# Order of the token-form products in chunk 0, place of chunk 1's W2 split, and engine of the second norm of tiles 9 to 15

## The diff under test

`form_mm(4)` and `rest_mm(3)` go behind the first scale's sum, `form_mm(5)` comes after the second one's, and the later form products are put behind other hidden tiles of `start`. ScalarE's copies of them move in its list. The W2 split of chunk 1, four high parts on ScalarE and four low parts on VectorE, moves from the end of chunk 0 into the first group of chunk 1. The second norm of tiles 9 to 15 is issued on GpSimd (as `tensor_scalar`, in step `LAG_NORM`, after that step's `ratio`) instead of VectorE. The renamed semaphore is left out.

```diff
@@ -499,6 +499,12 @@
                 nc.gpsimd.tensor_tensor(rows_of(yT[:, g], j), padded(eav, j)[:, :, 1:SEG], rows_of(ek, j),
                                         ALU.mult).then_inc(y_done, 1)
 
+            def second_norm(t):
+                pool.wait_ge(rs2_ready, t + 1)
+                wait(pool, x2T_ready, t - 1)
+                nc.gpsimd.tensor_scalar(x2n[:, t % 2, :], xa[:, t, :], nm[:, t:t + 1], rs2[:, t:t + 1],
+                                        ALU.add, ALU.mult).then_inc(x2n_pool, 1)
+
             def second_shift(t):
                 pool.wait_ge(rs2_ready, t + 1)
                 nc.gpsimd.tensor_tensor(nmr2[:, t:t + 1], nm[:, t:t + 1], rs2[:, t:t + 1],
@@ -533,6 +539,9 @@
                 t = at(s, LAG_RESIDUAL)
                 if t is not None and t < ACT_NORMS:
                     second_shift(t)
+                t = at(s, LAG_NORM)
+                if t is not None and t >= ACT_NORMS:
+                    second_norm(t)
 
             def weight_forms(c):
 
@@ -707,12 +716,7 @@
             form_low(1)
             act.wait_ge(l_ready, TOPK)
             nc.scalar.activation(lexp[:, :, :], lsel[:, :, :], ACT.Exp, scale=1.0 / X_SCALE).then_inc(lexp_ready, 1)
-            form_low(2)
-            form_high(4)
-            form_low(3)
             nc.scalar.preload_act_table(ACT.Gelu_apprx_tanh)
-            form_high(5)
-            form_low(4)
 
             def high_w1(par, f):
                 nc.scalar.activation(w1h[:, par, :, f * P:(f + 1) * P], stage1[:, :, f * P:(f + 1) * P],
@@ -765,13 +769,17 @@
                     act.wait_ge(sc_ready, f + 1)
                     high_w1(0, f)
                     if f == 0:
+                        form_low(2)
+                        form_high(4)
+                        form_high(5)
+                    if f == 1:
+                        form_low(3)
+                    if f == 2:
+                        form_low(4)
                         form_low(5)
+                    if f == 3:
                         form_high(6)
-                    if f == 1:
-                        form_low(6)
                         form_high(7)
-                    if f == 3:
-                        form_low(7)
                 act.wait_ge(bias_ready, 1)
                 for f in range(FT):
                     act.wait_ge(gsc_ready, f + 1)
@@ -780,6 +788,9 @@
                     act.wait_ge(sc_ready, HID + 1)
                     act.wait_ge(g_ready, f + 1)
                     high_hidden(0, 0, f)
+                    if f == 1:
+                        form_low(6)
+                        form_low(7)
                 act.wait_ge(sc_ready, W2 + 1)
                 for f in range(FT):
                     high_w2(0, f)
@@ -794,8 +805,6 @@
                     if n >= 3:
                         act.wait_ge(s_ready, n - 2)
                     high_part(1, n)
-                for f in range(FT):
-                    high_w2(1, f)
                 high_tokens(1)
                 up(0, 0, 3)
 
@@ -824,6 +833,9 @@
                 act.wait_ge(p5_mm, g + 1)
                 nc.scalar.activation(g32[:, 1, :], psP3, ACT.Copy).then_inc(p5_kept, 1)
                 prepared = not (isinstance(c, int) and c == NCH - 1)
+                if first and where == 0:
+                    for f in range(FT):
+                        high_w2(1, f)
                 if prepared and where == 2:
                     act.wait_ge(sc_ready, c + 1 + NS)
                     act.wait_ge(s_ready, c * 4 + 1)
@@ -916,12 +928,6 @@
                 dve.wait_ge(x1_ready, t + 1)
                 nc.vector.tensor_scalar(nm[:, t:t + 1], sm[:, t:t + 1], -1.0 / C, None, ALU.mult).then_inc(nm_ready, 1)
 
-            def second_norm(t):
-                dve.wait_ge(rs2_ready, t + 1)
-                wait(dve, x2T_ready, t - 1)
-                nc.vector.tensor_scalar(x2n[:, t % 2, :], xa[:, t, :], nm[:, t:t + 1], rs2[:, t:t + 1],
-                                        ALU.add, ALU.mult).then_inc(x2n_dve, 1)
-
             def low(t):
                 dve.wait_ge(xh_ready, t + 1)
                 nc.vector.scalar_tensor_tensor(xl[:, :, t * P:(t + 1) * P],
@@ -987,8 +993,6 @@
                     minus_second_mean(t)
                 if u is not None:
                     terms(u)
-                if at(s, LAG_NORM) is not None and at(s, LAG_NORM) >= ACT_NORMS:
-                    second_norm(at(s, LAG_NORM))
                 if n < TILES:
                     aggregate(n)
                 if at(s, LAG_LOW) is not None:
@@ -1262,8 +1266,6 @@
                 for n in range(5, WP):
                     low_part(1, 1, n)
                 collect(0, 0, 1, 3)
-                for f in range(FT):
-                    low_w2(1, 1, f)
                 low_tokens(1)
                 up(0, 0, 3)
 
@@ -1291,6 +1293,9 @@
                         low_part(c + 1, 1 - par, n)
                 begin_down(cd, pd, nd)
                 collect(cd, pd, nd, 0)
+                if first and where == 0:
+                    for f in range(FT):
+                        low_w2(1, 1, f)
                 if prepared and where == 2:
                     for n in range(3):
                         low_part(c + 1, 1 - par, n)
@@ -1457,8 +1462,6 @@
                 form_mm(3)
                 rest_mm(1)
                 rest_mm(2)
-                form_mm(4)
-                rest_mm(3)
 
             def sum_one(col):
                 pe.wait_ge(q_ready, col + 1)
@@ -1491,9 +1494,10 @@
 
                 early_forms()
                 sum_one(0)
+                form_mm(4)
+                rest_mm(3)
+                sum_one(1)
                 form_mm(5)
-                rest_mm(4)
-                sum_one(1)
                 for f in range(FT):
                     pe.wait_ge(w1h_ready, f + 1)
                     for k in range(CT):
@@ -1508,12 +1512,13 @@
                                                 start=False, stop=(k == CT - 1))
                     last.then_inc(up_mm, 1)
                     if f == 0:
+                        rest_mm(4)
                         rest_mm(5)
+                    if f == 1:
                         form_mm(6)
-                    if f == 1:
-                        rest_mm(6)
                         form_mm(7)
                     if f == 2:
+                        rest_mm(6)
                         rest_mm(7)
                 sum_one(W2)
```

More of the change, by code:

```diff
@@ L271, in wkv_moe_kernel @@
         nmr2_ready = sem("nmr2_ready")
-        x2n_dve = sem("x2n_dve")
+        x2n_pool = sem("x2n_pool")
         x2n_act = sem("x2n_act")
@@ L344, in wait_x2n @@
             else:
-                eng.wait_ge(x2n_dve, t - ACT_NORMS + 1)
+                eng.wait_ge(x2n_pool, t - ACT_NORMS + 1)
         def y_bank(t):
```

## What the kernel has to compute

```python
def reference(x, ctx_2048, time_decay, time_first, gate_w, w1, b1, w2, b2):
    # _layernorm without gain or bias, eps 1e-5; x and ctx (8, 256, 512) float32
    x = x + wkv(time_decay, time_first, _layernorm(x), ctx_2048)
    x = x + ffn(_layernorm(x), gate_w, w1, b1, w2, b2)
    return x

def wkv(time_decay, time_first, k, v):        # a scan over the 256 positions
    w, u = -jnp.exp(time_decay), time_first
    def step(carry, kv_t):
        aa, bb, pp = carry
        kt, vt = kv_t
        q = jnp.maximum(pp, u + kt)
        e1, e2 = jnp.exp(pp - q), jnp.exp(u + kt - q)
        y_t = (e1 * aa + e2 * vt) / (e1 * bb + e2)
        ...   # state for the next position: the same with pp + w and kt
        return new_carry, y_t
    ...

def ffn(hidden_states, gate_w, w1, b1, w2, b2):   # E = 8 experts, d 512, dff 2048
    x = hidden_states.reshape(-1, d)              # 2048 tokens
    router_logits = x @ gate_w.T
    _, sel = jax.lax.top_k(router_logits.sum(axis=0), 2)   # two experts for all tokens
    rw = jax.nn.softmax(router_logits[:, sel], axis=1)
    h = jax.nn.gelu(jnp.einsum('nd,kdf->knf', x, w1[sel]) + b1[sel][:, None, :])
    y = jnp.einsum('knf,kfd->knd', h, w2[sel]) + b2[sel][:, None, :]
    return jnp.einsum('nk,knd->nd', rw, y)
```

## Baseline

| | us |
|---|---|
| time, median of 3 runs | 779.31 |
| lowest, highest | 778.97, 779.93 |
| profiled execution's own time | 777.06 |
| its span | 775.3 |
| TensorE busy in the span | 703.4 (91%) |
| VectorE busy | 507.0 (65%) |
| ScalarE busy | 391.1 (50%) |
| GpSimd busy | 114.1 (15%) |

### One profiled run, no edit

How to read it: one execution, slowest core, us unless ns; L and a number is a source line. 1 busy time by engine, 2 the same in 40 slices (tenths; PEclk the granted TensorE clock), 3 DMA queues, 4 the chain that set the end, 5 groups by cost and what they waited for, 6 DMA issues and landing times.

```text
span 775.3 us, 9755 instructions
## 1 busy us (share of the span) xinstructions
PE 703.4 (91%) x3362; PEld 341.4 (44%) x3362; DVE 507.0 (65%) x818; ACT 391.1 (50%) x632; POOL 114.1 (15%) x115
## 2 busy tenths in 40 slices
PE   3356567897999999999999999999999999999998
PEld 2345453343444444444444444444444444444443
DVE  6999985689855675467546754675467546544443
ACT  4679865546335644564456445644564446444430
POOL 2455520097300020002000200020002000000000
PEclk9556769999999999999999999999999999999999
DMA  9300004110300020002000200020002000000112
GB/s 317 120 1 0 1 1 136 55 55 0 109 1 1 21 88 1 0 15 95 1 0 6 104 0 1 5 105 0 0 2 107 0 0 0 1 0 1 55 61 103
DMA packets 17108, 30.44 MB, mean 39 GB/s; under 512 B 800, under 2 KB 2984, under 8 KB 17072
## 3 DMA queue, kind: packets, MB, share of 16 engines
q1 hardware_dynamic: 16896, 29.89, 11.2%
q10 hardware_dynamic: 176, 0.09, 0.0%
HBM read 25.78 MB, written 4.19 MB: 39 GB/s over the span
## 4 chain that ended last, share of the span: by engine, by line
PE 75%; DVE 1%; issue 0%; DVEq 0%
PE ps L1532 14%; PE ps L1534 14%; PE ps L1533 14%; PE ps L1558 11%; PE ps L1562 11%; PE ps L1560 11%; PE ps L1475 0%; PE ps L1476 0%; PE ps L1477 0%; DVE arena_y L1094 0%; DVE xa L1226 0%; DVE xa L1209 0%; PE ps L1419 0%; DVEq L1224 0%
## 5 line engine op out<-in xcount | busy, mean ns | idle before, releaser
L1532 PE MATMUL ps<-arena_y,arena_v 128*128 128x512 f16 x512 | 194.7, 380 | 5.5 <-DVE xa L1226 5.5
L1533 PE MATMUL ps<-arena_y,arena_v 128*128 128x512 f16 x512 | 194.6, 380 | 0.0
L1534 PE MATMUL ps<-arena_y,arena_v 128*128 128x512 f16 x512 | 194.6, 380 | 0.0
L1274 DVE SCALAR_TENSOR_TENSOR arena_v<-arena_t,scale,arena_v 128x512 f16<-128x512 f32 x112 | 85.9, 767 | 119.3 <-ACT arena_v L810 119.3
L1226 DVE SCALAR_TENSOR_TENSOR xa<-ps,rwd,xa 128x512 f32<-128x512 f32 x128 | 95.7, 748 | 69.8 <-PE ps L1534 69.3
L806 ACT ACTIVATE arena_t<-arena_t,bias,gsc 128x512 f32<-128x512 f32 x84 | 67.9, 808 | 98.2 <-DVE arena_t L1307 52.9
L810 ACT ACTIVATE arena_v<-arena_t,scale 128x512 f16<-128x512 f32 x112 | 80.8, 722 | 5.1
L1532 PEld LDWEIGHTS ps<-arena_y,arena_v 128*128 128x128 f16 x512 | 50.2, 98 | 67.3 <-DVE xa L1226 6.5
L1534 PEld LDWEIGHTS ps<-arena_y,arena_v 128*128 128x128 f16 x512 | 50.2, 98 | 60.8 <-issue 0.8
L1533 PEld LDWEIGHTS ps<-arena_y,arena_v 128*128 128x128 f16 x512 | 50.2, 98 | 60.3 <-issue 0.6
L541 POOL TENSOR_TENSOR arena_s<-stage 128x512 f32<-128x512 f32 x7 | 9.3, 1332 | 326.3 <-DMA stage<-in_L_ffn_w_dram 326.3
(11 more groups left out here) (212 smaller groups left out, 1145.7 us busy)
## 6 DMA issues: line engine op xcount, KB each, us to landing
stage<-in_L_ffn_w_dram SPq DMA_DIRECT2D x15, 1024.0 KB, 5.3
arena_v<-in_ctx_dram SPq DMA_DIRECT2D x4, 1024.0 KB, 14.4
out_dram<-xa SPq DMA_DIRECT2D x16, 256.0 KB, 2.0
xa<-in_x_dram SPq DMA_DIRECT2D x3, 1024.0 KB, 12.7
xa<-in_x_dram SPq DMA_DIRECT2D x4, 256.0 KB, 4.4
stage<-in_L_ffn_w_dram SPq DMA_DIRECT2D x4, 256.0 KB, 3.4
b2b<-in_L_ffn_b_dram SPq DMA_DIRECT2D x2, 256.0 KB, 6.9
b1rows<-in_L_ffn_b_dram ACTq DMA_DIRECT2D x1, 64.0 KB
```

Of the source, the lines that this page charges most:

```text
L1274: nc.vector.scalar_tensor_tensor(hl[:, n, f, :], g32[:, slot, :], scale[:, par, HID:HID + 1], hh[:, n, f, :], ALU.mult, ALU.subtract).then ...
L1532: nc.tensor.matmul(psB[t], hid_h, w2h[:, par, f, :], start=(f == 0), stop=False)
L1533: nc.tensor.matmul(psB[t], hid_h, w2l[:, par, f, :], start=False, stop=False)
L1534: last = nc.tensor.matmul(psB[t], hid_l, w2h[:, par, f, :], start=False, stop=(f == FT - 1))
```

## A guess before measuring

It took TensorE to set the end from the head of chunk 0 on. From 779.3 us it took 7.2 us of waits and added 0.4 us for tile 9: 772.5 us, given as 772.4, range 770.3 to 774.8.

## Measured

Run time went down by 1.2%.

| | before | after |
|---|---|---|
| time, median, us | 779.62 (4 runs) | 768.66 (4 runs) |
| lowest, highest | 778.97, 780.06 | 766.51, 771.43 |
| profiled execution's own time | 777.06 | 766.94 |
| its span | 775.3 | 765.1 |
| TensorE / VectorE / GpSimd busy | 703.4 / 507.0 / 114.1 | 701.5 / 503.3 / 119.1 |

The ratio is 0.988 with a 95% interval of 0.9851 to 0.9909: faster by 7.1 to 11.6 us. The forecast of 772.4 us and its range, 770.3 to 774.8, lie above the measured median. The forecast gain was 6.9 us, from a time before of 779.3; the measured one is 11.0.

The account below looks back on a forecast made before the run.

Parts of the forecast that it names:

- the ring between ScalarE's copies and TensorE's rest products: Head of chunk 0: a copy idles 3.66 us for TensorE's rest product, ahead of the W1 part TensorE misses for 1.30 us.
- a loss of 0.4 us for the norm: First stage: with the second norm on GpSimd, only tile 9 queues behind a ratio and may cost 0.4 us.
- nothing for the clock: Whole kernel: the sum 779.3 - 7.2 + 0.4 = 772.5 us holds no term for the clock.
- 4.9 + 1.6 + 0.7 = 7.2 us go: Head of chunk 0: TensorE's waits for W1 high parts (4.9 us) and for sums (1.6 and 0.7 us) all go.
- the 0.7 us of small waits: Head of chunk 0: TensorE's waits for sums behind VectorE's bounds, the 0.7 us beside the 1.6, go too.
- VectorE's late collections, taken to stay whole: Near 190 us: TensorE's wait of 3.9 us stays, as VectorE's backlog stands ahead of the moved W2 split.
- moving the W2 split of chunk 1 gives and costs nothing: Chunk 1: the split lies in a group with spare time on both engines, so it gives and costs nothing.
- GpSimd's longer norm hides: First stage: the norm costs GpSimd about 0.77 us, hidden as the transposition waits 1.14 us for the previous tile's low part.
- all behind moves with TensorE: Behind the head of chunk 0: everything is paced from TensorE and moves with it.

## Review

### Why the forecast had the main cause right and missed three terms of the sum

The main cause is the ring between ScalarE's copies and TensorE's rest products in the head of chunk 0: ScalarE's list held a copy that needed a later rest product ahead of the next high part of W1 that TensorE needed first. TensorE, which sets the end from there on, waited 4.9 us in three places for W1's high parts and 1.6 us for a sum. With only the form products and their copies moved, the kernel took 769.26 us against 778.55, a ratio of 0.9883 (0.9866 to 0.9900); these waits were gone, and from the router's total (the `ones` product on the logits, which ends the first stage) to the first products of chunk 1 with `wfh` it took 82.29 us in place of 90.80. The whole change gives 0.9880 (0.9851 to 0.9909), 768.66 us against 779.62. The forecast took 7.2 us for these waits, a loss of 0.4 us for the norm and nothing for the clock: 772.5 us, given as 772.4. Below, a matmul of 512 columns is called slow where it ran at half clock: it then follows the last by 0.43 us instead of 0.22.

Point by point:

- The forecast said that ScalarE's list holds the W1 part behind a copy that waits for TensorE, and that 4.9 + 1.6 + 0.7 = 7.2 us go. That is right in its mechanism and too small in its size. The first two went in full; of the 0.7 us of small waits 0.6 stayed, since TensorE still comes to those sums before VectorE has its bound. VectorE's late collections, taken to stay whole, went from 5.5 to 5.0 us, with the form products moved alone too; why is open. Together 6.5 + 0.1 + 0.5 = 7.1 us of idle time. But a stop costs TensorE more than its idle time in the profile: matmuls in a row start 0.22 us apart, and idle time is counted only from 0.38 us behind the last start, so each stop takes 0.16 us more (at one wait shown as 1.30 us the starts on both sides lie 1.68 us apart). Five stops are gone, which is 0.8 us that the forecast left out.
- It said that moving the W2 split of chunk 1 gives and costs nothing: right. With the split put back in chunk 0 the kernel took 769.73 us, a ratio of 0.9879, against 0.9880, and from the router's total on the traces of the two differ by slow matmuls alone.
- It said that the transposition waits 1.14 us for the low part of the tile before, so that GpSimd's longer norm hides, and that tile 9 costs 0.4 us: wrong. The norm moved alone gave 0.9979 (0.9963 to 0.9994), a gain of 0.5 to 2.9 us. From the residual ahead of the first moved norm (98.23 us before, 97.61 after) to the router's total (116.76 us before, 115.20 after) it takes 17.6 to 17.8 us in the four traces with the norm on GpSimd and 18.3 to 18.5 in the four without, 0.8 us more in the mean. That wait was no slack: the low part came late because the norm of the next tile stood in front of it in VectorE's list. VectorE in the kernel before:

```profile
108.29 0.55 DVE L922 TENSOR_SCALAR arena_s<-xa,nm,rs 128x512 f32<-128x512 f32 x1
108.75 0.68 DVE L927 SCALAR_TENSOR_TENSOR xl<-ps,xh 128x512 f16<-128x512 f32 x1
109.36 0.17 DVE L933 TENSOR_REDUCE logits<-ps 128x8 f32<-128x24 f32 x1
```

VectorE had no idle time from 104 to 111 us, and the transpositions started every 1.96 us (107.56 to 113.44, three steps). After, GpSimd and TensorE:

```profile
109.74 0.77 POOL L505 TENSOR_SCALAR arena_s<-xa,nm,rs 128x512 f32<-128x512 f32 x1 [0.98 <-ACT rs L656]
...
110.56 0.66 PE L1382 MATMUL ps<-ident,arena_s 128*128 128x128 f32 x4 [0.90 <-POOL arena_s L505]
...
112.31 0.66 PE L1382 MATMUL ps<-ident,arena_s 128*128 128x128 f32 x4 [0.90 <-POOL arena_s L505]
```

A norm of 0.77 us instead of 0.55 us, and yet the last two steps are 1.75 us each (108.81 to 110.56 to 112.31): it left the list that set the pace, and VectorE now has idle time in this stretch (0.43 us ahead of 105.09, 0.26 us ahead of 110.16). Tile 9 did queue behind a ratio (a wait of 1.13 us at 100.59), and from that same residual its transposition came 0.9 us later than before (2.98 us against 2.09), not 0.4; the following tiles made it up.

- It said that all behind moves with TensorE: right, for from chunk 1 to the end both traces take 567.7 us. But the sum put the clock at nothing, without a reason. Behind the wait of 3.90 us for a collection seven matmuls were slow, 7 x 0.21 = 1.5 us; behind the 3.74 us of the kernel after none was. TensorE's timeline before and after:

```profile
191.88 0.61 PE L1532 MATMUL ps<-arena_y,arena_v 128*128 128x512 f16 x1 [3.90 <-DVE xa L1226]
192.28 0.63 PE L1533 MATMUL ps<-arena_y,arena_v 128*128 128x512 f16 x1
192.71 0.63 PE L1534 MATMUL ps<-arena_y,arena_v 128*128 128x512 f16 x1
```

```profile
183.18 0.39 PE L1537 MATMUL ps<-arena_y,arena_v 128*128 128x512 f16 x1 [3.74 <-DVE xa L1230]
183.41 0.38 PE L1538 MATMUL ps<-arena_y,arena_v 128*128 128x512 f16 x1
```

This is not a property that the change gave the kernel: with the W2 split put back and the wait at 3.75 us, twelve matmuls were slow, though TensorE's list is the same. So it differs from execution to execution. With products put into the waits of the kernel before, in the head and here, the time fell to a ratio of 0.9968 (0.9957 to 0.9980), and the 12 runs lay within 1.7 us, where 23 of the kernel before lay within 3.7 us. Such stretches add 1.6 to 3.3 us to the time of the kernel before, and probably make much of its scatter. The page "TensorE: Matmul & The Clock Gate" of the Trainium skill, in its Part 1, says of the slow matmuls at a kernel's start that their number differs between runs of one kernel. Inside this kernel, behind waits of 3.74 to 3.92 us, six traces had 0, 0, 7, 7, 8 and 12, which agrees.

The two spans differ by 10.2 us, and the traces give all of it. Ahead of the router's total it is 1.6 us, of which 0.6 was already there at 94 us, before the norm acts, and 0.9 came while the norm did. Between it and chunk 1 it is 8.6 us: 7.1 of idle time, 0.8 for the five stops, 1.5 of half clock behind the long wait, less 0.8 because nine matmuls right behind the router's total were slow and not five. The 0.6 and what the clock gave and took belong to these two executions and not to the change.

With the waits at 7.9 us and the norm at a gain of 0.8 the forecast's sum would have been 779.3 - 7.9 - 0.8 = 770.6 us. The 1.9 us from there to the median of 768.66 are about what half clock behind one long wait costs, 1.7 to 1.9 us on average, but the four runs of the kernel after lie 4.9 us apart and can't place them: that part of the miss may be clock or chance.

What stays open: with the form products alone the measured gain was 7.8 to 10.4 us, and idle time and stops explain 7.9. Products that filled the head's waits of the kernel before brought between 0.4 us of loss and 1.5 us of gain, so clock there may be in the rest, but is not shown. The whole change gained no more than the form products alone (0.9880 and 0.9883), though the norm alone gave 0.9979; with intervals of 0.2 to 0.3% either way the times can't show the two adding up, and only the traces do. The three traces with a long wait of 3.9 us all had slow matmuls behind it (7, 7 and 8), of the three with 3.74 or 3.75 us only one; whether the slightly shorter wait keeps the clock more often, six executions can't settle.

### What to carry to other kernels

Where an engine that runs its list in order copies a result that the limiting engine makes only at the end of its present group, put behind that copy nothing that the limiting engine needs next. Before you take a wait for an engine that is never idle as slack, look at what stands ahead of the awaited instruction in its list: here taking that away shortened the step, though the work became slower elsewhere. Measure a stop of TensorE from start to start, not by its idle time. And for a change of about 1%, count the matmuls at half clock in both traces, behind the long waits and where the first stage ends, before the difference of two spans is read, and widen the range by what they cost.

### What the runs showed of the hardware

- The granted clock can be down behind a wait of 2.27 us: with the norm moved alone it was 0.50 from 127.0 to 130.4 us, and six matmuls had 0.61 to 0.63 us instead of 0.38. In the kernel before the same wait, 2.28 us, was followed by none.
- With the head's waits filled and the long one not, the first matmuls after the 3.92 us ran at full clock, and the first slow one began 1.1 us behind the wait's end (194.22 against 193.11): the fall can come when the engine is at work again.
- The mean granted clock of an execution says little of its time: two runs of the kernel after with 0.948 and 0.949 took 766.94 and 771.43 us. The first stage, where TensorE is not always the limit, is in that mean too: in the kernel before the granted clock was 0.60 from 40 to 80 us, with TensorE busy for 23.9 of the 40 us.
- A stop of TensorE between 512-column matmuls at full clock costs its idle time in the profile and 0.16 us more: a wait shown as 1.30 us put the starts 1.68 us apart, against 0.22 in a row.
- The norm, `tensor_scalar` on 128x512 f32, took 0.77 us on GpSimd beside a working VectorE in six of its seven instances and 0.78 us in the seventh, as the 0.77 us of the two first norms at the kernel's start; on VectorE it took 0.55 us. GpSimd's `tensor_tensor` on the same shape took 1.09 to 1.72 us in the kernel after.
